# Clearing the semaphores of a stage inside the next stage, in an eight-core decoder kernel

**Trace summary.** How to read it: one execution, slowest core, us unless ns; L and a number is a source line. 1 busy time by engine, 2 the same in 40 slices (tenths; PEclk the granted TensorE clock), 3 DMA queues, 4 the chain that set the end, 5 groups by cost and what they waited for, 6 DMA issues and landing times. The chain is left out here.

```text
span 664.6 us, 6763 instructions; the slowest of 8 cores (659.1 to 664.6 us)
## 1 busy us (share of the span) xinstructions
PE 383.4 (58%) x1485; PEld 226.7 (34%) x1486; DVE 486.5 (73%) x1286; ACT 306.7 (46%) x687; POOL 301.4 (45%) x172
## 2 busy tenths in 40 slices
PE   2289899489580438677686778697766220000322
PEld 1157677347340324343433343444332120000111
DVE  4368778448576197988888897979796569995554
ACT  1257767224133558575866858575853220000011
POOL 5303500070041059697897889796989300001000
PEclk9769899859695858988998988887988765555555
DMA  3494000000000262507070606133340000001000
GB/s 84 118 303 130 3 1 2 1 0 1 0 0 2 45 210 54 201 19 237 2 254 0 234 21 194 62 104 153 79 176 0 1 8 2 0 6 14 1 0 8
DMA packets 23899, 45.40 MB, mean 68 GB/s; under 512 B 7354, under 2 KB 13619, under 8 KB 23731
## 3 DMA queue, kind: packets, MB, share of 16 engines
q1 hardware_dynamic: 23219, 44.82, 21.8%
q10 hardware_dynamic: 640, 0.16, 0.2%
HBM read 42.49 MB, written 0.39 MB: 65 GB/s over the span
## 5 line engine op out<-in xcount | busy, mean ns | idle before, releaser
L1510 POOL TENSOR_TENSOR m_read<-m_state,m_c_rep 128x1024 f32<-128x1024 f32 x64 | 149.1, 2351 | 27.6 <-DVE m_state L1495 27.5
L1426 PE MATMUL bank<-m_read,ident 128*128 128x512 f32 x256 | 135.6, 672 | 29.8 <-POOL m_read L1510 29.8
L1456 ACT ACTIVATE bank<-bank,w_a 128x256 f32<-128x256 f32 x256 | 101.8, 455 | 39.8 <-DVE m_state L1495 39.3
L1475 POOL TENSOR_TENSOR m_inp<-m_u_kept,m_b_rep 128x1024 f32<-128x1024 f32 x40 | 93.5, 2345 | 41.2 <-DMA m_b_rep<-m_rows 30.7
L1495 DVE TENSOR_TENSOR_SCAN m_state<-bank,m_state,m_inp 128x256 f32<-128x256 f32 x128 | 84.7, 729 | 10.1 <-ACT bank L1456 9.1
L1495 DVE TENSOR_TENSOR_SCAN m_state<-bank,m_inp 128x256 f32<-128x256 f32 x128 | 77.5, 670 | 13.6 <-POOL m_read L1510 7.0
L1426 PEld LDWEIGHTS bank<-m_read,ident 128*128 128x128 f32 x256 | 51.6, 212 | 93.5 <-issue 47.2
L448 DVE TENSOR_REDUCE s_top<-bank 128x1 f32<-128x512 f32 x64 | 43.9, 686 | 14.6 <-PE bank L395 13.4
L529 ACT ACTIVATE s_prob<-bank,s_shift 128x512 f32<-128x512 f32 x64 | 43.9, 687 | 22.7 <-DVE s_shift L455 22.6
L2105 PE MATMUL bank<-db_follow,db_below 77*77 77x512 f16 x2 | 1.3, 633 | 78.1 <-DVE db_follow L2048 76.1
L426 PE MATMUL bank<-s_probt,s_vpad 128*128 128x128 f32 x320 | 43.3, 285 | 0.0
(11 more groups left out here) (425 smaller groups left out, 775.6 us busy)
## 6 DMA issues: line engine op xcount, KB each, us to landing
m_b_rep<-m_rows SPq DMA_DIRECT2D x32, 512.0 KB, 9.8
m_c_rep<-m_rows SPq DMA_DIRECT2D x32, 512.0 KB, 9.1
w_taps<-in_mb_conv SPq DMA_DIRECT2D x1, 2048.0 KB
w_in_w<-in_mb_in SPq DMA_DIRECT2D x1, 1024.0 KB
s_k<-kparts SPq DMA_DIRECT2D x6, 128.0 KB
s_q<-qparts SPq DMA_DIRECT2D x6, 128.0 KB
w_out_w<-in_mb_out SPq DMA_DIRECT2D x1, 512.0 KB
w_xp_w<-in_mb_xp SPq DMA_DIRECT2D x1, 384.0 KB
```

What stands on the lines that cost most here:

```text
L1426: done = pe.matmul(self.chip.bank[:, SUM, :], self.chip.ident[:], m.read[:, q % READS, n % PAIR].rearrange("p c t -> p (c t)"), start=(n = ...
L1456: last = a.activation(self.half(DECAY + at % DECAYS, c), m.step[:, c], ACT.Exp, scale=m.w.a[:, k // CHUNKS, c, n:n + 1])
L1475: return eng.tensor_tensor(lanes(m.inp[:, q % INPUTS]), u.unsqueeze(1).broadcast_to([P, PAIR, NCH, CH]), over_channels(m.b_rep, p), ALU.mult)
L1510: g.tensor_tensor(m.read[:, q % READS], lanes(m.state[:, p]), over_channels(m.c_rep, p), ALU.mult)\
```

**Starting point.**

| what | before |
|---|---|
| measured, median of 3 | 667.92 us |
| measured, lowest to highest | 666.39 to 669.74 us |
| the profiled execution, its own time | 666.45 us |
| its span (core 0, the slowest) | 664.6 us |
| spans of the 8 cores | 659.1 to 664.6 us |
| mean granted TensorE clock, die 0 and die 1 | 0.792 and 0.788 |
| VectorE busy | 486.5 us, 73% |
| TensorE busy | 383.4 us, 58% |
| ScalarE busy | 306.7 us, 46% |
| GpSimd busy | 301.4 us, 45% |

**Reference program.**

```python
x = x + _L0_attn_ref(_layernorm(x), w_q, w_k, w_v, w_o)              # causal, 16 heads, rotary
x = x + _L0_xattn_ref(_layernorm(x), ctx, ctx, Wq, bq, Wk, bk, ...)  # 16 heads over 77 tokens
x = x + _L0_ffn_ref(_layernorm(x), centroids, biases, Wr, br, ...)   # 16 experts, top 2, and 2 shared
x = x + _L1_attn_ref(_layernorm(x), norm_w, ..., fnorm_b)            # 4 Mamba layers, 16 states
x = x + _L1_xattn_ref(ctx, _layernorm(x))                            # time-warping alignment, traced back
x = x + _L1_ffn_ref(_layernorm(x), w_gate, w_up, w_down)             # ternary weights, 8-bit activations
```

**Modification.**

`clear` and its block are gone. `run` now keeps the semaphores of the finished stage allocated (`used`) until the next stage has ended. A new function, `sweep`, sets them to zero from within the first block of that next stage. In cross-attention and in Mamba SyncE and GpSimd take half of them each; in the experts, the alignment and the feed-forward stage SyncE takes all. GpSimd clears those of the last stage in the block that stores the output. Four semaphores get another name, since two stages now hold theirs at the same time.

```diff
--- before.py
+++ after.py
@@ -44,6 +44,7 @@
         self.nc, self.ctx, self.dram = nc, ctx, dram
         nc.disable_value_cache = True
         self.sem_ctx, self.stage_sems = ctx, []
+        self.used, self.used_ctx = [], ExitStack()
         self.x = self.sb(ctx, "x_resid", [P, NT, D])
         self.own = self.sb(ctx, "own_resid", [P, NT // SHARERS, D])
         self.ident = self.sb(ctx, "ident", [P, P])
@@ -58,20 +59,23 @@
         self.stage_sems.append(sem)
         return sem
 
-    def clear(self, sems):
-
-        with self.nc.Block() as block:
-            for n, engine in enumerate((block.vector, block.scalar, block.gpsimd, block.sync, block.tensor)):
-                @engine
-                def _(e, n=n):
-                    for sem in sems[n::5]:
-                        e.sem_clear(sem)
+    def sweep(self, engine, share=0, shares=1):
+
+        for sem in self.used[share::shares]:
+            engine.sem_clear(sem)
+        self.swept += 1.0 / shares
 
     def run(self, stage, *args):
-        with ExitStack() as self.sem_ctx:
-            self.stage_sems = []
-            stage(self, *args)
-            self.clear(self.stage_sems)
+
+        self.sem_ctx, self.stage_sems, self.swept = ExitStack(), [], 0.0
+        stage(self, *args)
+        self.retire()
+
+    def retire(self):
+
+        assert self.swept == 1.0 or not self.used
+        self.used_ctx.close()
+        self.used, self.used_ctx = self.stage_sems, self.sem_ctx
 
 
 class Chain:
@@ -584,7 +588,7 @@
         xn = chip.sb(ctx, "xi_xn", [P, NT, D])
         xnt = chip.sb(ctx, "xi_xnt", [P, TOK])
         ln = LayerNorm(chip, ctx, "xi_ln", chip.x, xn)
-        t_done, xnt_ready, q_done, out = (chip.sem("xi_" + n) for n in ("t_done", "xnt_ready", "q_done", "out"))
+        t_done, xnt_ready, q_done, out = (chip.sem("xq_" + n) for n in ("t_done", "xnt_ready", "q_done", "out"))
         with nc.Block() as block:
             @block.tensor
             def _(pe):
@@ -604,6 +608,14 @@
             @block.vector
             def _(v):
                 ln.vector(v)
+
+            @block.sync
+            def _(sp):
+                chip.sweep(sp, 0, 2)
+
+            @block.gpsimd
+            def _(g):
+                chip.sweep(g, 1, 2)
 
 
 def cross_core(chip, q_t, kblk, vblk, mixt):
@@ -781,6 +793,10 @@
             def _(g):
                 routing.pool(g)
                 mix.pool(g)
+
+            @block.sync
+            def _(sp):
+                chip.sweep(sp)
 
             @block.vector
             def _(v):
@@ -1295,6 +1311,11 @@
                 def _(g):
 
                     g.memset(m.h_t[:, 0:PAD], 0.0).then_inc(zero, 1)
+                    chip.sweep(g, 0, 2)
+
+                @block.sync
+                def _(sp):
+                    chip.sweep(sp, 1, 2)
 
                 @block.vector
                 def _(v):
@@ -2382,6 +2408,11 @@
                 sp.dma_start(out.rearrange("(t p) d -> p t d", p=P), chip.own[:]).then_inc(stored, 16)
                 sp.wait_ge(stored, 16)
 
+            @block.gpsimd
+            def _(g):
+                chip.sweep(g)
+        chip.used_ctx.close()
+
 
 def laid_out(a):
```

**Effect.** The edit saved 1.2% of the run time.

The changed kernel takes 659.25 us (median of 4 runs, 658.6 to 660.32) against 667.15 us of the kernel before (665.64 to 669.74): a ratio of 0.9879, 95% interval 0.985 to 0.9908, which is 6.1 to 10.0 us less, 8.1 us at its middle. The profiled execution took 659.33 us; its slowest core is core 2, with a span of 657.5 us, where before it was core 0 with 664.6 us.

The account below looks back on a forecast made before the run. The prediction took serial idle time at stage boundaries as the cost: 6.8 us at five boundaries plus about 1.0 at the sixth, 7.8 us; 667.9 less 7.8 gives 660.1, forecast as 660.2 us, between 657.5 and 664.0.

Parts of the forecast that it names:

- The sum: At five stage boundaries VectorE's 8.4 us idle less 5 times 0.32 saves 6.8 us; with 1.0 at the sixth, 7.8 us.
- the block ahead of the store: At the sixth boundary, clears begin at 660.7 and the output's store is issued at 661.72 us; removing them saves about 1.0 us.
- That all of it was serial: At the six stage ends, all 7.8 us saved were claimed to be serial time on the path to the end.
- The clears beside other work: In the next stages' first blocks and beside the output's store, the moved clears were claimed to cost nothing.
- the way to no gain: Opening layer norms of five stages slow by about 1.2 us each beside the clears; 6 us come back, kernel ends at 666 us.
- A term that was too small: Beside the output's store, about 27 clears at 44 ns on GpSimd need 1.2 us, hidden by the store's 2.9 us.
- The largest sweep: After Mamba, some 60 clears would take 2.7 us at GpSimd's price, on SyncE, whose first transfer there waits longer.
- The rest is only shifted.: The rest of the kernel only moves in time; Mamba's scan keeps its own limits, with no change in size counted.

**Why the prediction was right.**

The main cause: clearing a stage's semaphores in a block of their own kept all five engines out of work, 0.9 to 1.8 us at each of six stage ends, on the one path that exists there; inside the next stage's first block the same clears run on engines that have nothing to do. VectorE's idle time at the six boundaries fell from 9.69 to 1.87 us, the mean of eight cores, and the kernel's time went from 667.15 to 659.25 us, a ratio of 0.9879 (0.985 to 0.9908).

- **The sum.** The prediction took the idle time before the first operation of each stage, subtracted the 0.32 us that a plain change of blocks takes, and added 1.0 us for the block ahead of the store: 7.8 us. The six gaps shrank by 7.82 us (the last of them by 0.94), and 660.2 us were forecast where 659.25 us were measured. Most of that difference is the starting point: the forecast set out from 667.92 us, and with one run more the kernel before stands at 667.15. The waits were read to 0.1 us on one core, so an agreement to 0.02 us is luck; an agreement to some 0.2 us is not. Reading the gaps off the waits worked because nothing else stood in them: at a stage boundary every engine waits for the same barrier, so VectorE's idle time is that of the whole core.
- **That all of it was serial.** The prediction put the whole of the gaps on the path to the end. With the clear block run twice the kernel took 674.66 instead of 667.02 us, a ratio of 1.0128 (6.5 to 10.5 us more), and the gaps grew by 8.15 us: within the noise the block's cost enters the end time one for one in both directions.
- **What of the block cost.** The prediction did not split it. With an empty block at each stage end, the clears staying in the next stage, the kernel took 660.72 us and the gaps grew by 2.0 us: 0.33 us for a barrier of five engines, six times. The other 5.8 us were clears. They were dealt out evenly, 12 or 13 to an engine behind Mamba, but TensorE began one only every 0.12 us (12 from 526.7 to 528.0 us) while SyncE began one every 0.055 us and was through at 527.2, so the slowest engine set the length of the block. Over the six blocks TensorE had 49 clears, which at 0.119 us each make just these 5.8 us; no run dealt them out otherwise.
- **The clears beside other work.** Nothing was counted for them, and that held: with every sweep beside a stage doubled the kernel took 658.6 us, a ratio of 0.9879 to before like that of the single sweeps. This also takes the ground from the way to no gain that the prediction named, clears that slow the layer norm beside them by some 1.2 us: from the start of its first to the start of its last operation Mamba's norm took 2.86 us with 26 clears on each of two engines beside it and 2.87 us with 13 or with none.
- **A term that was too small.** The prediction priced a clear by its duration on GpSimd, 44 ns, and so gave the 27 clears beside the output's store 1.2 us. They took from 655.3 to 657.2 us, 1.9 us, 71 ns from start to start. The store was taken to need 2.9 us, which is the time to the end of the span and has the closing drains and barrier in it; it landed 1.84 us after its issue, and on each of the eight cores the last clear ended within 0.02 us of that. The block did not grow by it: SyncE, which waits for the landing, was through its drain at 657.34 us and GpSimd at 657.25 (core 2). So this sweep is hidden with 0.1 us to spare, and not with more than half of the store's time, as the prediction had it; two clears more would have shown in the end time, by an estimate from their 71 ns. The largest sweep, 62 on SyncE, was given 2.7 us at most by the same price and took 3.8 us (524.9 to 528.7 us), 62 ns from start to start against a duration of 25; SyncE's first transfer there starts at 538.2 us, so it didn't matter.
- **What was not foreseen.** The span ends 2.2 us after the issue of the store instead of 2.7, and the passes of Mamba begin 0.32 instead of 0.67 us after its first block. With the clear block run twice it was 2.3 and 0.32 us, so neither the clears nor the barriers make the longer ones. The 0.35 us at Mamba lie between the barrier and VectorE's first operation: in the kernel before that operation starts 0.46 us after VectorE's own last step of the barrier does, on each of eight cores, and in the four other kernels 0.11 us. About 0.8 us of the difference between the two profiles has no cause that was shown; of the kernel before one execution was profiled, and whether it always has them is open.
- **"The rest is only shifted."** Mamba's passes took 312.4 us in the changed kernel, 1.5 us more than before (mean of eight cores), and attention ahead of its last gap 0.8 us less. The passes took 312.6 us with the clear blocks doubled, 312.8 with the sweeps doubled and 311.6 with empty blocks. They were as long where clears were added in a block as where they were taken out of it, which speaks against the change as the reason; what the reason is was not isolated. Cores of one execution differ in them by 3.7 us (271.5 to 275.2 us for the scans of the changed kernel), at the same instructions, so single profiles can't settle 1.5 us.

The granted clock of TensorE has no part in it: its mean was 0.785 to 0.798 of full speed on the eight cores before and 0.789 to 0.797 after.

**What to carry to other kernels.**

Where a kernel is cut into blocks with a barrier of all engines, look for blocks that compute nothing: their whole length is on the path to the end, and it can be read directly as the idle time of whichever engine works on both sides, less that of a plain boundary. Housekeeping such as clearing semaphores belongs beside the next block's work on engines that are idle there; if it must stay in a block, the starts seen here say to give the slowest sequencer less of it, which no run tried. Price such small instructions by the distance between their starts, not by their duration, and set the time they need against the moment at which the work that is to hide them is done, not against the end of the span.

**What the runs showed of the hardware.**

- A semaphore clear lasts 25 ns on SyncE, 41 on ScalarE, 44 on GpSimd, 54 on VectorE and 56 on TensorE, but in the largest clear block of the kernel before one followed the other only every 55, 67, 71, 85 and 119 ns, in the same order (the distance from the first start to the last, to the nanosecond, divided by one less than the number of clears). The Trainium skill ("Runtime: NRT & Kernel Launch", section "The ~15µs preamble/postamble breakdown") has the runtime reset 51 semaphores per engine in about 1.5 us, which would be some 30 ns apiece as an estimate; the nearest in this kernel is SyncE with 55 ns, and TensorE takes four times as long as that estimate; for clears inside a kernel the measured distances decide.
- A drain and barrier of all five engines, with nothing to drain, added 0.33 to 0.35 us to each of the six boundaries (mean of eight cores).
- The store of 128 KB took 2.2 to 2.5 us from its issue to its landing in the kernel before and 1.8 to 1.9 us in the four others, on each of eight cores, with the same instruction in the same place. I had expected either the clears or the barrier ahead of it to be the reason; with both of them doubled it was 1.8 to 1.9 us too.
